# Six linear-attention layers: a leaky slope in one ScalarE instruction, and key sums taken by TensorE products

## The chip, the cores and the metric

The kernel runs on the 8 cores of one Trainium2 chip. Each core takes one of the 8 sequences of 256 tokens, 128 wide, and runs the whole network on it with all weights; nothing is exchanged. The metric is the device time of the slowest core in microseconds (us).

A core has five engines that run apart and meet at semaphores: TensorE (PE) multiplies matrices into PSUM, VectorE (DVE) and ScalarE (ACT) do elementwise work and can read PSUM, GpSimd (POOL) does elementwise work outside PSUM, SyncE (SP) issues the transfers.

## The reference

The network is attention, a feed-forward block, a second attention, the feed-forward block again, a third attention, a mixture of experts, then the block of six layers that the change touches, and the mixture of experts once more. The block, cut to what matters:

```python
def _linear_attn(q, k, v):
    q = jax.nn.softmax(q, axis=-1)
    k = jax.nn.softmax(k, axis=-2)          # over the tokens
    context = jnp.einsum('bhnd,bhne->bhde', k, v)
    return jnp.einsum('bhnd,bhde->bhne', q, context)
...
for i in range(DEPTH):                       # 6 layers, 8 heads of 16
    xn = _layernorm(x, ln1_w[i], ln1_b[i])
    q, k, v = xn @ wq[i], xn @ wk[i], xn @ wv[i]    # split into heads
    attn = _linear_attn(q, k, v)
    x = attn @ wo[i] + bo[i] + x
    xn = _layernorm(x, ln2_w[i], ln2_b[i])
    hdn = xn @ w1[i]                         # 128 -> 512
    hdn = jnp.where(hdn >= 0, hdn, LEAKY_SLOPE * hdn)   # slope 0.01
    x = hdn @ w2[i] + x
```

## The kernel before, in words

The program is written by hand as one instruction list for each engine, with a semaphore for every hand-over; no scheduler changes the order. A sequence is two tiles of 128 tokens (T = 2, t = 0 and 1). PSUM has eight banks. `claim` gives them out in turn and makes PE wait until the reader of the bank's last holder has counted its semaphore. All products are in fp32, and the profile shows two MATMUL records for each of them (a transpose is one record, a product against the 128x128 identity two). `keep_busy(o, n)` puts n such products of the identity on PE where it would otherwise stand idle.

One layer is `e_layer(l)`, written three times, for PE, DVE and ACT, in two halves.

**Attention half.** After the normed tokens are turned (L342) and scaled to `xnT` (ACT L1418 for tile 0, DVE L953 for tile 1), PE makes the keys transposed, with channels on the partitions and the 256 tokens along the row (`e_kT`), then queries and values. DVE takes each channel's negated maximum (`e_km`, L1333). ACT takes the exponential of the keys, `e_kTe`, and in the same instruction their sum over the tokens, `e_ks[:, 0:1]` (L1620). PE turns both key tiles back (L813); ACT copies tile 0 out of PSUM (L1630), DVE tile 1 (L1346), into `e_k`. Then PE forms values times keys (`e_c`), DVE masks it by head into `e_ctx`, PE multiplies it by `wo` into `e_m`, and ACT copies it out with the factor 1 / key sum for each row (L1633). DVE takes the reciprocal of the key sum (L1352) between the sums of the query exponentials (L1349) and their reciprocal (L1354). `q_over_sum(t)` divides query tile t by its sums, two instructions in a row on DVE behind `e_ctx`; PE turns each (`q_turn`, L825), then come `keep_busy` with 2 products and the two products of the half's output (`e_y`), which DVE adds to `z`. On PE the queue around it reads

```python
mm(o[:, 0:P], e_ctx[:, :], wo).then_inc(S("e_m_mm"), 1)
for t in range(T):
    q_turn(t)
...
keep_busy(sums[0], 2)
pe.wait_ge(S("e_m"), l + 1)
```

**Feed-forward half.** PE makes the 512 hidden channels in four chunks of 128 channels by 256 tokens (`up`, 8 products, 16 records). For each chunk ACT writes 0.01 times it from PSUM into `e_h` (L1640), and DVE then writes the maximum of PSUM and `e_h` back into `e_h` (a `tt` call, recorded at L879). PE multiplies by `w2` (8 products, 16 records), chunk 0 first, and waits for each chunk's semaphore `e_h`.

In the profile every product of the helper `mm` stands at L329, and every `tensor_tensor` of DVE at L879; they are told apart by the names of their tiles. `e_h`, `e_k`, `e_v` and `e_qe` lie in one buffer that the profile calls `probs`.

Of the kernel before, what the change touches and what calls it, by code (L numbers as in the profile page):

```python
# [91 lines left out]
def hybrid_program(nc, w, out):  # L92
    with ExitStack() as ctx:
        def sb(name, shape, dt=F32):
            return ctx.enter_context(nc.sbuf_tensor(name, shape, dt))
# [149 lines left out]
        e_qT = sb("e_qT", [P, SEQ])  # L245
        e_kTe = sb("e_kTe", [P, SEQ])
        e_km = sb("e_km", [P, 1])
        e_ks = sb("e_ks", [P, 2])
        e_ctx = sb("e_ctx", [P, P])
        e_m = sb("e_m", [P, P])  # L250

# [3 lines left out]
        def S(name):  # L255
            if name not in sems:
                sems[name] = ctx.enter_context(nc.semaphore(name))
            return sems[name]
# [8 lines left out]
        def claim(pe, name, sem, value, among=None):  # L267
            banks = among or ring["banks"]
            taken[banks] = taken.get(banks, -1) + 1
            b = banks[taken[banks] % len(banks)]  # L270
            if b in freed_by:
                pe.wait_ge(*freed_by[b])
            freed_by[b] = (S(sem), value)
            where[name] = b
            return ps[:, b, :]

        def bank(name):
            return ps[:, where[name], :]
# [48 lines left out]
        def _(pe):  # L327
# [465 lines left out]
            def e_layer(l):  # L793
# [23 lines left out]
                for t in range(T):  # L817
                    pe.wait_ge(S(f"e_k{t}"), l + 1)
                    last = mm(o[:, 0:P], e_v[:, t, :], e_k[:, t, :], t == 0, t == T - 1)
                last.then_inc(S("e_c_mm"), 1)  # L820

                def q_turn(t):
                    o = claim(pe, ("e_qT", l, t), f"e_qT{t}", l + 1)
# [39 lines left out]
        def _(dve):  # L863
# [8 lines left out]
            def marked(ins):  # L872

                own[0] += 1
                ins.then_inc(S("dve_own"), 1)
                return own[0]

            def tt(o, a, b, op):
                return dve.tensor_tensor(o, a, b, op)  # L879
# [438 lines left out]
            def e_layer(l, centered):  # L1318
# [28 lines left out]
                for t in range(T):  # L1347
                    dve.wait_ge(S("e_qexp"), T * l + t + 1)
                    last = dve.tensor_reduce(e_qm[:, 1, t, :], heads(e_qe[:, t, :]), X, ALU.add)  # L1349
                summed = marked(last)  # L1350
                dve.wait_ge(S("e_kexp"), l + 1)
                dve.reciprocal(e_ks[:, 1:2], e_ks[:, 0:1]).then_inc(S("e_krec"), 1)  # L1352
                dve.wait_ge(S("dve_own"), summed)
                link(dve.reciprocal(e_qm[:, 2, :, :], e_qm[:, 1, :, :]))  # L1354

                def q_over_sum(t):
                    tt(heads(e_qe[:, t, :]), heads(e_qe[:, t, :]), on_head(e_qm[:, 2, t, :]), ALU.mult)\
                        .then_inc(S("e_qn"), 1)
# [2 lines left out]
                dve.wait_ge(S("constants"), MADE["bd16"])  # L1361
                tt(e_ctx[:, :], bank(("e_c", l))[:, 0:P], bd16[:, :, :].rearrange("p h d -> p (h d)"), ALU.mult)\
                    .then_inc(S("e_ctx"), 1)
                for t in range(T):
                    q_over_sum(t)
                t = 0
                dve.wait_ge(S("e_qT_mm"), T * l + t + 1)
                dve.tensor_copy(e_qT[:, tile_cols(t)], bank(("e_qT", l, t))[:, 0:P]).then_inc(S(f"e_qT{t}"), 1)
# [7 lines left out]
                dve.wait_ge(S("e_zb"), l + 1)  # L1376
                tiled_apply(u + 1, sum_and_stats(u + 1, add("e_y", "e_y_mm")))
                ln_turned(u + 1, col(2), col(3))
                for c in range(NF):

                    dve.wait_ge(S("e_u_mm"), NF * l + c + 1)
                    dve.wait_ge(S("e_hs"), NF * l + c + 1)
                    tt(e_h[:, c, :], bank(("e_u", l, c))[:, 0:SEQ], e_h[:, c, :], ALU.max).then_inc(S("e_h"), 1)
                add = add("e_d", "e_d_mm")
                if l + 1 < DEPTH:
                    return sum_and_stats(u + 2, add)
# [23 lines left out]
        def _(act):  # L1410
# [204 lines left out]
            def e_layer(l):  # L1615
                u = LN_OF["E"] + 2 * l
                col = lambda kind: cols[:, kind * DEPTH + l:kind * DEPTH + l + 1]
                ln_out(u, col(0), col(1))
                act.wait_ge(S("e_kmax"), l + 1)
                act.activation(e_kTe[:, :], bank(("e_kT", l))[:, 0:SEQ], ACT.Exp, bias=e_km[:, :],  # L1620
                               accum_out=e_ks[:, 0:1]).then_inc(S("e_kexp"), 1)
                act.wait_ge(S("e_v_mm"), l + 1)
                act.activation(e_v[:, :, :].rearrange("p t f -> p (t f)"), bank(("e_v", l))[:, 0:SEQ], ACT.Copy)\
                    .then_inc(S("e_v"), 1)
                for t in range(T):
                    act.wait_ge(S("e_qsub"), T * l + t + 1)
                    act.activation(e_qe[:, t, :], e_qe[:, t, :], ACT.Exp).then_inc(S("e_qexp"), 1)
                    if t == 0:
                        act.wait_ge(S("e_k_mm"), T * l + 1)
                        act.activation(e_k[:, 0, :], bank(("e_k", l, 0))[:, 0:P], ACT.Copy).then_inc(S("e_k0"), 1)  # L1630
                act.wait_ge(S("e_m_mm"), l + 1)
                act.wait_ge(S("e_krec"), l + 1)
                act.activation(e_m[:, :], bank(("e_m", l))[:, 0:P], ACT.Copy, scale=e_ks[:, 1:2]).then_inc(S("e_m"), 1)  # L1633
                t = T - 1
                act.wait_ge(S("e_qT_mm"), T * l + t + 1)
                act.activation(e_qT[:, tile_cols(t)], bank(("e_qT", l, t))[:, 0:P], ACT.Copy).then_inc(S(f"e_qT{t}"), 1)
                ln_out(u + 1, col(2), col(3))
                for c in range(NF):
                    act.wait_ge(S("e_u_mm"), NF * l + c + 1)
                    act.activation(e_h[:, c, :], bank(("e_u", l, c))[:, 0:SEQ], ACT.Copy, scale=LEAKY)\  # L1640
                        .then_inc(S("e_hs"), 1)

            phase_a()
            ffn(0, "F")
# [227 lines left out]
```

## Time and profile before

| | us |
|---|---|
| median of 2 runs (217.56 and 217.80) | 217.68 |
| profiled execution | 218.13 |
| its span, core 0, the slowest | 216.4 |
| spans of the other cores | 212.7 to 216.3 |
| granted TensorE clock, all cores | 0.984 to 0.992 |

Busy time of core 0: PE 185.9 (86% of the span), DVE 141.5 (65%), ACT 91.3 (42%), POOL 55.9 (26%). The span is the time from the first to the last instruction; the 1.7 us between it and the profiled execution's time lie around the program. A share of 86% for PE holds the `keep_busy` products as well, so it doesn't say that PE's work sets the time: in each stretch one has to see which wait ends last.

### The profile page before, as it was taken

How to read it: one execution, taken by the hardware profiler on the slowest of the kernel's cores; microseconds unless marked ns; L12 is line 12 of the kernel's file. 1: busy time of each engine (PE TensorE's matmuls, PEld its weight loads, DVE VectorE, ACT ScalarE, POOL GpSimd, SP SyncE). 2: the span in 40 equal slices, each digit the busy share in tenths (PEclk: the TensorE clock that was granted, in tenths of full speed). 3: DMA queues.
4: the chain of work that ended last, by engine and by line, in shares of the span. 5: the costliest groups of instructions: out<-in, count | busy, mean ns of one | idle time of the engine just before them, and what ended most of it. 6: DMA issues, size and time to landing. Idle time of an engine off the chain costs nothing.

```text
span 216.4 us, 3855 instructions; the slowest of 8 cores (212.7 to 216.4 us)
## 1 busy us (share of the span) xinstructions
PE 185.9 (86%) x1341; PEld 157.3 (73%) x1341; DVE 141.5 (65%) x522; ACT 91.3 (42%) x238; POOL 55.9 (26%) x100
## 2 busy tenths in 40 slices
PE   6786999899798999999877977977977968978994
PEld 5675977798776777788756856856946957857893
DVE  2357559985646987556867567566666665765685
ACT  2341407722524899847531331331231231242671
POOL 3407421503531863102131031031021111111120
PEclk9998899999999999999999999999999999999999
DMA  4989991000000000000000000000000000000000
GB/s 85 335 282 322 355 321 68 2 3 2 0 3 0 0 0 3 5 0 0 3 0 0 0 5 0 0 0 5 0 0 3 2 0 0 3 0 0 2 3 24
DMA packets 1859, 9.92 MB, mean 46 GB/s; under 512 B 224, under 2 KB 880, under 8 KB 1456
## 3 DMA queue, kind: packets, MB, share of 16 engines
q1 hardware_dynamic: 1840, 9.67, 14.4%
q8 instruction: 11, 0.18, 0.3%
q14 instruction: 8, 0.07, 0.1%
HBM read 9.54 MB, written 0.13 MB: 45 GB/s over the span
## 4 chain that ended last, share of the span: by engine, by line
PE 50%; DVE 24%; issue 9%; ACT 8%; POOL 5%; DMA 2%; DVEq 0%; SPq 0%; POOLq 0%
PE ps L329 42%; POOL rstd L1723 3%; PE ps L342 3%; DVE st L910 3%; DVE z L879 3%; ACT xnT L1418 2%; DVE turns L879 2%; DVE d_comb L1281 2%; DMA x<-in_x 2%; ACT e_kTe L1620 2%; DVE xn L935 2%; DVE xn L938 1%; DVE e_km L1333 1%; DVE b_kmax L1083 1%; DVE values L879 1%
## 5 line engine op out<-in xcount | busy, mean ns | idle before, releaser
L329 PE MATMUL ps<-ident 128*128 128x128 f32 x328 | 44.8, 286 | 2.2 <-POOL ident L1665 1.6
L329 PEld LDWEIGHTS ps<-ident 128*128 128x128 f32 x328 | 41.6, 200 | 3.4 <-POOL ident L1665 1.6
L1723 POOL TENSOR_TENSOR rstd<-var_eps,neg_half 128x1 f32<-128x1 f32 (+1 forms) x26 | 14.5, 577 | 89.2 <-DVE var_eps L913 67.4
L1418 ACT ACTIVATE xnT<-ps,w_c 128x128 f32<-128x128 f32 x12 | 5.5, 457 | 40.4 <-PE ps L342 40.4
L342 PE MATMUL ps<-ident,xn 128*128 128x128 f32 x34 | 10.5, 320 | 11.9 <-DVE xn L935 7.3
L329 PE MATMUL ps<-xnT,w_e 128*128 128x128 f32 x120 | 17.1, 286 | 1.9 <-ACT xnT L1418 0.3
L329 PEld LDWEIGHTS ps<-xnT,w_e 128*128 128x128 f32 x120 | 14.7, 191 | 4.3 <-issue 3.8
L342 PEld LDWEIGHTS ps<-ident,xn 128*128 128x128 f32 x34 | 4.7, 143 | 17.5 <-DVE xn L935 7.2
L879 DVE TENSOR_TENSOR probs<-ps,probs 128x256 f32<-128x256 f32 x24 | 9.1, 421 | 6.9 <-ACT probs L1640 6.7
L879 DVE TENSOR_TENSOR z<-ps,z 128x128 f32<-128x128 f32 x24 | 6.8, 283 | 8.3 <-PE ps L329 8.3
L329 PE MATMUL ps<-w_e,probs 128*128 128x128 f32 x96 | 12.1, 280 | 0.0
L329 PEld LDWEIGHTS ps<-w_e,probs 128*128 128x128 f32 x96 | 11.2, 191 | 0.8
L1640 ACT ACTIVATE probs<-ps 128x256 f32<-128x256 f32 x24 | 8.5, 382 | 7.0 <-PE ps L329 6.5
L1442 ACT ACT_TABLE_LOAD x7 | 9.0, 1283 | 0.1
L953 DVE TENSOR_SCALAR xnT<-ps,w_c 128x128 f32<-128x128 f32 x12 | 4.9, 410 | 5.8 <-PE ps L342 5.8
L1416 ACT ACTIVATE xnT<-ps 128x128 f32<-128x128 f32 x5 | 1.4, 277 | 17.1 <-PE ps L342 17.1
L935 DVE TENSOR_SCALAR xn<-xn,rstd 128x128 f32<-128x128 f32 x22 | 6.3, 286 | 3.2 <-POOL rstd L1723 0.2
L329 PE MATMUL ps<-w_d,values 128*128 128x128 f32 x64 | 8.1, 275 | 0.0
L329 PEld LDWEIGHTS ps<-w_d,values 128*128 128x128 f32 x64 | 7.9, 192 | 0.2
L1765 POOL TENSOR_TENSOR c_km<-c_kc,quarter 128x1024 fp32r<-128x1024 f32 x3 | 5.6, 1893 | 4.9 <-DVE c_kc L1164 4.9
L879 DVE TENSOR_TENSOR probs<-ps,c_max 128x384 f32<-128x384 f32 (+1 forms) x12 | 6.8, 590 | 0.0
L1723 POOL TENSOR_TENSOR root<-var_eps,pos_half 128x4 f32<-128x4 f32 x2 | 2.2, 1097 | 17.6 <-DVE var_eps L898 17.6
(267 smaller groups left out, 442.4 us busy)
## 6 DMA issues: line engine op xcount, KB each, us to landing
w_e<-in_w_e SPq DMA_DIRECT2D x1, 2496.0 KB, 28.4
w_b<-in_w_b SPq DMA_DIRECT2D x1, 2112.0 KB, 12.3
w_e<-in_w_e SPq DMA_DIRECT2D x1, 1664.0 KB, 22.1
w_e<-in_w_e SPq DMA_DIRECT2D x1, 832.0 KB, 16.9
w_d<-in_w_d SPq DMA_DIRECT2D x1, 776.0 KB, 14.7
w_f<-in_w_f SPq DMA_DIRECT2D x1, 512.0 KB, 5.5
w_c<-in_w_c SPq DMA_DIRECT2D x1, 396.5 KB, 12.3
w_a<-in_w_a SPq DMA_DIRECT2D x1, 192.0 KB, 3.8
```

What stands on the lines that cost most here:

```text
L329: return pe.matmul(o, lhsT, rhs, start=start, stop=stop, skip_group_check=True)
L342: pe.transpose(o[:, 0:P], xn[:, t, :], ident[:, :]).then_inc(S("ln_T"), 1)
L879: return dve.tensor_tensor(o, a, b, op)
L910: return marked(dve.bn_stats(st[:, t, :], z[:, t, :]))
L935: dve.tensor_scalar(xn[:, t, :], xn[:, t, :], rstd[:, t:t + 1], None, ALU.mult).then_inc(S("ln_xn"), 1)
L953: last = dve.tensor_scalar(xnT[:, tile_cols(t)], o, w_col, b_col, ALU.mult, ALU.add)
L1281: return dve.tensor_reduce(d_comb[:, t, :], d_he[:, t, :].rearrange("p (e f) -> p f e", e=NE), X, ALU.add)
L1418: last = act.activation(xnT[:, 0:P], o, ACT.Identity, bias=b_col, scale=w_col)
L1442: act.activation(table_use[:, :], neg_half[:, 0, 0:1], function)
L1640: act.activation(e_h[:, c, :], bank(("e_u", l, c))[:, 0:SEQ], ACT.Copy, scale=LEAKY)\
L1723: return pool.tensor_tensor(o, a, half, ALU.pow)
L1765: pool.tensor_tensor(c_km[:, 4 * i:4 * i + 4, :], c_kc[:, i - 1, :].unsqueeze(1).to_broadcast([P, 4, SEQ]), quarter[:, :].unsqueeze(2).to_ ...
```

## The change

The leaky slope becomes one ScalarE instruction for each chunk, the activation Prelu with alpha 0.01, which reads PSUM and writes `e_h`; the four DVE maxima of a layer go. The key sum is no longer taken by the exponential's `accum_out`; PE takes it by products of the turned keys `e_k` (stationary) with a column of ones (one moving column), both tiles into one more PSUM bank, and DVE takes the reciprocal from there, between the two `q_over_sum` instructions.

```diff
@@ TensorE, e_layer, behind the products e_c
                 last.then_inc(S("e_c_mm"), 1)
+                o = claim(pe, ("e_ks", l), "e_krec", l + 1)
+                for t in range(T):
+                    last = mm(o[:, 0:1], e_k[:, t, :], ones[:, 0:1], t == 0, t == T - 1)
+                last.then_inc(S("e_ks_mm"), 1)
@@ VectorE, e_layer
                     last = dve.tensor_reduce(e_qm[:, 1, t, :], heads(e_qe[:, t, :]), X, ALU.add)
-                summed = marked(last)
-                dve.wait_ge(S("e_kexp"), l + 1)
-                dve.reciprocal(e_ks[:, 1:2], e_ks[:, 0:1]).then_inc(S("e_krec"), 1)
-                dve.wait_ge(S("dve_own"), summed)
+                link(last)
                 link(dve.reciprocal(e_qm[:, 2, :, :], e_qm[:, 1, :, :]))
...
-                for t in range(T):
-                    q_over_sum(t)
+                q_over_sum(0)
+                dve.wait_ge(S("e_ks_mm"), l + 1)
+                dve.reciprocal(e_krec[:, :], bank(("e_ks", l))[:, 0:1]).then_inc(S("e_krec"), 1)
+                q_over_sum(1)
...
-                for c in range(NF):
-
-                    dve.wait_ge(S("e_u_mm"), NF * l + c + 1)
-                    dve.wait_ge(S("e_hs"), NF * l + c + 1)
-                    tt(e_h[:, c, :], bank(("e_u", l, c))[:, 0:SEQ], e_h[:, c, :], ALU.max).then_inc(S("e_h"), 1)
@@ ScalarE, e_layer
-                act.activation(e_kTe[:, :], bank(("e_kT", l))[:, 0:SEQ], ACT.Exp, bias=e_km[:, :],
-                               accum_out=e_ks[:, 0:1]).then_inc(S("e_kexp"), 1)
+                act.activation(e_kTe[:, :], bank(("e_kT", l))[:, 0:SEQ], ACT.Exp, bias=e_km[:, :])\
+                    .then_inc(S("e_kexp"), 1)
...
-                act.activation(e_m[:, :], bank(("e_m", l))[:, 0:P], ACT.Copy, scale=e_ks[:, 1:2]).then_inc(S("e_m"), 1)
+                act.activation(e_m[:, :], bank(("e_m", l))[:, 0:P], ACT.Copy, scale=e_krec[:, :]).then_inc(S("e_m"), 1)
...
-                    act.activation(e_h[:, c, :], bank(("e_u", l, c))[:, 0:SEQ], ACT.Copy, scale=LEAKY)\
-                        .then_inc(S("e_hs"), 1)
+                    act.activation(e_h[:, c, :], bank(("e_u", l, c))[:, 0:SEQ], ACT.Prelu, alpha=LEAKY)\
+                        .then_inc(S("e_h"), 1)
```

On DVE, in the attention half of a layer, from the copy of the second key tile to the copy of the first query tile, stood before:

```order
L1346 COPY probs<-ps 128x128 [waits e_k_mm]
L1349 TENSOR_REDUCE e_qm<-probs 128x8 [waits e_qexp] x2
L1352 RECIPROCAL e_ks<-e_ks 128x1 [waits e_kexp]
L1354 RECIPROCAL e_qm<-e_qm 128x16 [waits dve_own]
L879 TENSOR_TENSOR e_ctx<-ps,bd 128x128 [waits constants,e_c_mm,dve_own]
L879 TENSOR_TENSOR probs<-probs,e_qm 128x128 x2
L1368 COPY e_qT<-ps 128x128 [waits e_qT_mm]
```

and stands now:

```order
L1350 COPY probs<-ps 128x128 [waits e_k_mm]
L1353 TENSOR_REDUCE e_qm<-probs 128x8 [waits e_qexp] x2
L1355 RECIPROCAL e_qm<-e_qm 128x16 [waits dve_own]
L883 TENSOR_TENSOR e_ctx<-ps,bd 128x128 [waits constants,e_c_mm,dve_own]
L883 TENSOR_TENSOR probs<-probs,e_qm 128x128
L1367 RECIPROCAL e_krec<-ps 128x1 [waits e_ks_mm]
L883 TENSOR_TENSOR probs<-probs,e_qm 128x128
L1371 COPY e_qT<-ps 128x128 [waits e_qT_mm]
```

The reciprocal of the key sum moved from ahead of the query reciprocal to between the two divisions of the queries, and waits for PE.

On PE, at the same place, from values times keys to the half's output products, stood before:

```order
L329 MATMUL ps<-probs 128x128 [waits e_k0,e_v,ln_xT0]
L329 MATMUL ps<-probs 128x128 [waits e_k1]
L329 MATMUL ps<-w_e,e_ctx 128x128 [waits e_ctx,ln_xT1]
L825 MATMUL ps<-ident,probs 128x128 [waits e_qn,e_kexp]
L825 MATMUL ps<-ident,probs 128x128 [waits e_qn,e_qsub]
L329 MATMUL ps<-ident 128x128 [waits e_v,e_qsub]
L329 MATMUL ps<-ident 128x128
L329 MATMUL ps<-e_m,e_qT 128x128 [waits e_qT0,e_m]
```

and stands now:

```order
L329 MATMUL ps<-probs 128x128 [waits e_k0,e_v,ln_xT0]
L329 MATMUL ps<-probs 128x128 [waits e_k1]
L329 MATMUL ps<-ones,probs 128x1 [waits ln_xT1]
L329 MATMUL ps<-ones,probs 128x1
L329 MATMUL ps<-w_e,e_ctx 128x128 [waits e_ctx,e_kexp]
L829 MATMUL ps<-ident,probs 128x128 [waits e_qn,e_qsub] x2
L329 MATMUL ps<-ident 128x128 [waits e_k0,e_v]
L329 MATMUL ps<-ident 128x128
L329 MATMUL ps<-e_m,e_qT 128x128 [waits e_qT0,e_m]
```

Two one-column products came in ahead of `e_m`'s product; the bank that each later claim gets is one further on, so the waits for freed banks name other readers.

On DVE, in the feed-forward half, stood before:

```order
L953 TENSOR_SCALAR xnT<-ps,w_c 128x128 [waits ln_T]
L879 TENSOR_TENSOR probs<-ps,probs 128x256 [waits e_hs,e_u_mm] x4
L879 TENSOR_TENSOR z<-ps,z 128x128 [waits e_d_mm]
L910 BN_STATS st<-z 128x6 [waits z_sum]
L879 TENSOR_TENSOR z<-ps,z 128x128 [waits e_d_mm]
```

and stands now:

```order
L957 TENSOR_SCALAR xnT<-ps,w_c 128x128 [waits ln_T]
L883 TENSOR_TENSOR z<-ps,z 128x128 [waits e_d_mm]
L914 BN_STATS st<-z 128x6 [waits z_sum]
L883 TENSOR_TENSOR z<-ps,z 128x128 [waits e_d_mm]
L910 BN_AGGR mv<-st 128x2 [waits dve_own]
```

The four maxima are gone. On ACT the order and the count of instructions are as before, the seven table loads among them and at the same places; in the six layers there is none.

## Rows read from the trace of the kernel before

**Rows 1.** The page: span, and busy us (share) of each engine.
```profile
span 216.4 us, 3855 instructions; the slowest of 8 cores (212.7 to 216.4 us)
PE 185.9 (86%) x1341; PEld 157.3 (73%) x1341; DVE 141.5 (65%) x522; ACT 91.3 (42%) x238; POOL 55.9 (26%) x100
```

**Rows 2.** One line's instructions: durations in ns min/median/max, first and last start.
```profile
L1620 ACT ACTIVATE e_kTe<-ps,e_km x6: 473/473/474, 112.6 to 191.3; 128x256 f32<-128x256 f32 x6
```

**Rows 3.** Chain that ended last, second layer: start us, us, what.
```profile
131.75 0.81 PE ps L329 x6
...
135.90 3.59 PE ps L329 x28
```

**Rows 4.** Timeline, feed-forward half, second layer: start us, us, engine, what.
```profile
137.65 0.28 PE L329 MATMUL ps<-xnT,w_e 128*128 128x128 f32 x1
137.90 0.35 PE L329 MATMUL ps<-w_e,probs 128*128 128x128 f32 x1
...
132.60 1.73 PE L329 MATMUL ps<-ident 128*128 128x128 f32 x14
...
136.84 0.38 ACT L1640 ACTIVATE probs<-ps 128x256 f32<-128x256 f32 x1 [1.09 <-PE ps L329]
...
137.33 0.42 DVE L879 TENSOR_TENSOR probs<-ps,probs 128x256 f32<-128x256 f32 x1 [1.12 <-ACT probs L1640]
```

**Rows 5.** Timeline, PE, the same place in the sixth layer.
```profile
198.87 2.02 PE L329 MATMUL ps<-xnT,w_e 128*128 128x128 f32 x16
...
200.87 2.02 PE L329 MATMUL ps<-w_e,probs 128*128 128x128 f32 x16
```

**Rows 6.** Timeline of ACT in the same layer, all four chunks.
```profile
136.84 1.50 ACT L1640 ACTIVATE probs<-ps 128x256 f32<-128x256 f32 x4 [1.09 <-PE ps L329]
```

**Rows 7.** The page's and the lines' groups: busy us, mean ns.
```profile
L1442 ACT ACT_TABLE_LOAD x7 | 9.0, 1283 | 0.1
...
L1449 ACT ACTIVATE turns<-ps 128x256 f32<-128x256 f32 x8 | 3.0, 383 | 4.1 <-PE ps L329 3.9
...
L879 DVE TENSOR_TENSOR probs<-ps,probs 128x256 f32<-128x256 f32 x24 | 9.1, 421 | 6.9 <-ACT probs L1640 6.7
```

**Rows 8.** Timeline, attention half, second layer, ACT and PE.
```profile
128.36 0.47 ACT L1620 ACTIVATE e_kTe<-ps,e_km 128x256 f32<-128x256 f32 x1 [1.49 <-DVE e_km L1333]
128.73 0.19 ACT L1620 ACTIVATION_READ_ACCUMULATOR e_kTe<-ps,e_km 128x1 f32 x1
...
129.07 0.48 PE L813 MATMUL ps<-ident,e_kTe 128*128 128x128 f32 x2 [0.31 <-ACT e_kTe L1620]
...
130.12 0.39 PE L329 MATMUL ps<-probs 128*128 128x128 f32 x2
...
131.04 0.46 PE L329 MATMUL ps<-w_e,e_ctx 128*128 128x128 f32 x2 [0.53 <-DVE e_ctx L879]
131.34 0.41 PE L825 MATMUL ps<-ident,probs 128*128 128x128 f32 x2
...
132.09 0.68 PE L329 MATMUL ps<-e_m,e_qT 128*128 128x128 f32 x4
```

**Rows 9.** Timeline, attention half, second layer, DVE.
```profile
129.80 0.47 DVE L1349 TENSOR_REDUCE e_qm<-probs 128x8 f32<-128x128 f32 x2
130.19 0.15 DVE L1352 RECIPROCAL e_ks<-e_ks 128x1 f32<-128x1 f32 x1
130.30 0.25 DVE L1354 RECIPROCAL e_qm<-e_qm 128x16 f32<-128x16 f32 x1
130.60 0.29 DVE L879 TENSOR_TENSOR e_ctx<-ps,bd 128x128 f32<-128x128 f32 x1
130.81 0.48 DVE L879 TENSOR_TENSOR probs<-probs,e_qm 128x128 f32<-128x128 f32 x2
```

**Rows 10.** Timeline: one-column products of the first feed-forward block, and their reader.
```profile
25.07 0.36 PE L329 MATMUL ps<-ones,turns 128*128 128x1 f32 x2
...
25.47 0.22 DVE L1050 TENSOR_SCALAR f_r<-ps 128x1 f32<-128x1 f32 x2 [0.90 <-PE ps L329]
```

More of the change, by code:

```diff
@@ L247, in hybrid_program @@
         e_km = sb("e_km", [P, 1])
-        e_ks = sb("e_ks", [P, 2])
+        e_krec = sb("e_krec", [P, 1])
         e_ctx = sb("e_ctx", [P, P])
```

## The prediction
> **What bounds the kernel now.** I read the page first. PE is busy for 86% of the span and DVE for 65% [rows 1], but PE's share contains filler products, so it settles nothing; the layer has to be read wait by wait. The one line that each layer runs once, the key exponential, starts at 112.6 us in the first layer and at 191.3 us in the sixth [rows 2]: a layer takes (191.3 - 112.6) / 5 = 15.74 us, six take 94 us, and 1 us of the whole is 0.17 us in each layer. The change touches nothing outside them. The chain that ended last tells on whom a layer hangs at the two places of the change. In the feed-forward half it is PE without a break, 28 records from 135.90 us [rows 3]; neither ACT nor DVE stands in it there. In the attention half the chain comes to PE with 6 records from 131.75 us [rows 3], which are filler products and the two output products behind them. So a faster ACT or DVE helps only where PE stands still for them. The timeline shows these places to a hundredth of a us. I give numbers of the second layer.
>
> **Edit 1, the slope.** PE lays its records down one every (1.73 - 0.28) / 13 = 0.112 us when nothing is missing (14 fillers from 132.60 us, the last 0.28 long [rows 4]). Between the last record of `up` (137.65 us) and the first of the product with `w2` (137.90 us) lie 0.25 us [rows 4], so PE lost 0.14 us there. What it waited for: ACT writes 0.01 times chunk 0 from 136.84 for 0.38 us, DVE takes the maximum from 137.33 for 0.42 us and ends at 137.75 [rows 4], and PE starts 0.15 us behind that. An engine's end and PE's start lie that far apart elsewhere too: the masking on DVE ends at 130.89 [rows 9], its product starts at 131.04 [rows 8]. The sixth layer shows the same join: last record of `up` at 198.87 + 2.02 - 0.28 = 200.61, next at 200.87 us [rows 5], 0.26 us between them. With one ACT instruction, chunk 0 is ready at 136.84 + 0.38 + 0.15 = 137.37 us, ahead of the 137.65 + 0.11 = 137.76 us at which PE could take it. The other chunks have room: if Prelu costs what Copy does, ACT ends chunk 3 at 136.84 + 1.50 = 138.34 us [rows 6], and PE first wants it ten records on, at 137.76 + 1.12 = 138.88 us. Gain: **0.14 us** a layer, and no more, since PE then runs through. Of the four maxima, 4 x 0.42 = 1.7 us of DVE time a layer [rows 7], 1.5 us were hidden behind PE anyway; they cost nothing and give nothing. DVE's next task waits for PE.
>
> What does Prelu cost? No row shows one. Gelu on the same form, PSUM to `turns`, takes 383 ns [rows 7], Copy the same 0.38 us [rows 4]; the function didn't matter there. I take 0.38 us; the ends are 0.38 and, for a slope chosen in a second pass, twice that.
>
> Here a rule speaks against the change. DVE needs 421 ns for a 128x256 maximum that reads PSUM [rows 7], ACT 0.38 us to copy the same chunk [rows 4]. The Trainium skill, "ScalarE: Activation LUTs", Rules for kernel authors, says to use VectorE and not ScalarE for relu, max or mul, since VectorE is up to about three times as fast per element in bf16. By that rule the slope would stand on the wrong engine and the edit would lose; for fp32 out of PSUM this trace doesn't agree with it.
>
> **Edit 2, the exponential without its sum.** The key exponential ends at 128.36 + 0.47 = 128.83 us, and a second instruction, the read of the accumulator, at 128.73 + 0.19 = 128.92 us; PE's turns start at 129.07 us, 0.15 us behind the read [rows 8]. Without the read they start **0.09 us** earlier. Does this get through? The turned keys, their copies, the sums on DVE (129.80 to 130.27) and the query reciprocal (130.30) follow in one chain. The old reciprocal, 0.15 us at 130.19 [rows 9], lay in a pause: the query reciprocal waits for the sums, not for it, so taking it out gives nothing. `e_ctx` moves from 130.60 to 130.51 us with everything ahead of it.
>
> **Edit 3, two one-column products.** They stand on PE behind values times keys, whose last record starts at 130.12 + 0.39 - 0.28 = 130.23 us [rows 8], after edit 2 at 130.14. The nearest rows are the same kind of product in the first block: two records from 25.07 us take 0.36 us [rows 10], so 0.11 us apart and 0.25 us long. Four records start from 130.25 to 130.59 and the last ends at 130.84 us. PE would stand idle then until 130.95 us, the new start of `e_m`'s product (131.04 now, with 0.53 us of idle ahead of it [rows 8]). Cost on PE: nothing; that idle time is the cover.
>
> **Edit 4, the moved reciprocal.** DVE starts an instruction about 0.08 us before the one ahead ends (`e_ctx` 130.60 for 0.29 us, next at 130.81 [rows 9]). New times: first division 130.72, reciprocal 130.92 us. It has its products: ended 130.84, and a reader starts 0.04 us behind that (25.07 + 0.36 = 25.43, reader at 25.47 [rows 10]), so 130.88 us, 0.04 us to spare. The reciprocal delays the second division by its 0.15 us less the overlap of 0.08, about 0.08 us (two small readers of PSUM together take 0.22 us [rows 10], so 0.07 apart). The second division then starts at 131.00 us; now it starts at 130.81 + 0.48 - 0.28 = 131.01. And it is on the chain: it ends at 131.29, PE turns it from 131.34 + 0.41 - 0.30 = 131.45 us [rows 8], and the fillers and the output product (132.09) stand behind that turn in PE's queue. `e_m` wins 0.09 us, but PE doesn't come to use it. So edits 2 to 4 together give 0.00 to 0.01 us a layer. The bounds: 0.09 gained if the second division isn't what PE goes by; 0.10 lost if the reciprocal takes as long as the 16-column one (0.25 us [rows 9]) or its products come 0.1 us late.
>
> **Sum.** 6 x (0.14 + 0.00) = 0.84 us, with the hundredth about 0.87. The profiled execution took 218.13 us, 1.7 us of it around the span of 216.4 [rows 1]; it becomes 217.28 us, 0.39% less. On the median of 217.68 that is **216.8 us**. The two runs behind the median differ by 0.24 us.
>
> **The rivals.**
> *Prelu is slow (slower than before).* If it lasts D, ACT ends chunk 3 at 136.84 + 3 (D - 0.10) + D, since back to back ACT starts the next instruction 0.10 before the end of the one ahead (128.83 and 128.73 [rows 8]), and PE takes it 0.15 us later. Chunk 3 is taken now at 137.90 + 1.12 = 139.02 us. The sides meet at D = 0.58 us; at twice Copy's, 0.77 us, PE starts chunk 3 at 139.77, 0.75 us late, 4.5 us in six layers: 222.2 us. For it: no row of Prelu. Against it: Gelu's row. Chance 0.04.
> *The key sums come late or the reciprocal is long.* Edits 2 to 4 lose up to 0.10 us a layer: 216.8 + 0.6 = 217.4 us. For it: only 0.04 us to spare. Chance 0.14.
> *The saved read gets through.* 0.09 us a layer more: 216.3 us. For it: `e_m` and the first query tile are really earlier; against it: the order of PE's queue. Chance 0.10.
> *The join isn't a wait for DVE.* If PE loses the 0.14 us to the change of operands or to the instruction that waits, nothing comes of edit 1: 217.7 us. Against it: the hand-over time of 0.15 fits exactly. Chance 0.10.
> *Prelu needs another table.* A load takes 1283 ns [rows 7]; two a layer would give 12 x 1.28 = 15.4 us, 232 us. The order of the changed program has no load in the layers. Chance 0.01. The Trainium skill, "ScalarE: Activation LUTs", What ACT_TABLE_LOAD costs, adds a drain and gives about 2.66 us for a switch, by which it would be an estimated 32 us.
>
> **How the numbers follow.** The forecast has 0.61. Its own range is 216.5 to 217.1 us with the scatter of runs. To hold 8 in 10 the range takes in both neighbours in the attention half and the join without gain: **216.1 to 217.9 us**. Faster by over 2% would need 4.35 us, 0.73 us a layer, five times what PE stands still at the join: 0.01. Slower by over 2% are the slow Prelu near its upper end and the table: 0.02. Within 2%, about what a measurement of this kernel can tell from no change: 0.97.
>
> **What would show it.** Edit 1: the two records at the join 0.11 us apart, Prelu at 0.38 us. Edit 2: no accumulator read, PE's turns 0.15 us behind the exponential's end. Edit 3: idle time on PE still ahead of `e_m`'s product. Edit 4: the reciprocal 0.20 us behind the first division's start, the second 0.07 behind it; the output product as far behind the key exponential's start as now (132.09 - 128.36 = 3.73 us). A layer: 15.60 us instead of 15.74. The prediction is wrong if a layer differs by more than 0.1 us from that, above all if PE's turn of the second query tile waits longer than 0.15 us behind its division.

## The result

The changed kernel takes 216.21 us (median of 12 runs, 215.10 to 216.75) against 217.72 us before (11 runs). The ratio is 0.9933, 95% interval 0.9914 to 0.9953: 1.0 to 1.9 us less, and within the 2% that the prediction counted as no change. The forecast was 216.8 us, 0.87 us less. The range of 216.1 to 217.9 us held the time, but the gain is 1.5 us, and that the time fell inside the range is in part luck: the traces below show two gains larger than forecast and one loss that nobody forecast. In some executions of every kernel the cores of one die have a lower granted clock and the time is some per cent longer; the times compared here leave them out.

The page of the changed kernel, span and busy us of each engine, answers to [rows 1]:

```profile
span 215.1 us, 3849 instructions; the slowest of 8 cores (210.7 to 215.1 us)
PE 186.8 (87%) x1365; PEld 159.3 (74%) x1365; DVE 132.7 (62%) x498; ACT 91.2 (42%) x232; POOL 56.2 (26%) x100
```

PE has its 24 new records (four a layer), DVE lost 24 instructions and 8.8 us of work, ACT the six accumulator reads. DVE's 8.8 us against 1.5 us of gain are the first lesson: most of the work that went had been hidden behind PE.

The key exponential, once a layer, on core 2 (duration min/median/max in ns, first and last start; answers to [rows 2]):

```profile
L1618 ACT ACTIVATE e_kTe<-ps,e_km x6: 474/474/474, 112.7 to 190.3; 128x256 f32<-128x256 f32 x6
```

(190.3 - 112.7) / 5 = 15.52 us a layer instead of 15.74. Taken one by one, from exponential to exponential, the five intervals of this core are 15.43, 15.79, 15.44, 15.44 and 15.46 us; in the kernel before all five are 15.73 to 15.75. A layer gained 0.30 us, twice the forecast, and one layer, the same on all eight cores, gave 0.35 us back. The interval repeats to 0.02 us from core to core (the third aside: 15.50 to 15.59 us on four cores, 15.44 on the others), while the start of the first layer lies anywhere from 108.2 to 112.7 us (before: 109.0 to 112.6). So the layer intervals, not the times, settle what follows; a difference of 0.3 us in all drowns in that start.

**The join in the feed-forward half**, where PE goes from `up` to the product with `w2`. Timeline of PE and ACT in the fourth layer of core 2 (start us, us):

```profile
168.48 0.39 PE L329 MATMUL ps<-xnT,w_e 128*128 128x128 f32 x2
168.71 0.28 PE L329 MATMUL ps<-w_e,probs 128*128 128x128 f32 x1
...
168.71 1.95 PE L329 MATMUL ps<-w_e,probs 128*128 128x128 f32 x16
...
167.79 1.50 ACT L1638 ACTIVATE probs<-ps 128x256 f32<-128x256 f32 x4 [1.09 <-PE ps L329]
```

The last record of `up` starts at 168.48 + 0.39 - 0.28 = 168.59, the next at 168.71 us: 0.11 apart before rounding, against 0.25 in [rows 4]. And the 16 records from there on take 1.95 us; those of [rows 5] took 2.02. That second difference, 0.07 us, is in no term of the prediction. Prelu takes as long as Copy did:

```profile
L1638 ACT ACTIVATE probs<-ps 128x256 f32<-128x256 f32 x24 | 8.6, 383 | 7.0 <-PE ps L329 6.5
```

(the groups by line: busy us, mean ns, idle before). So the rule weighed in the prediction (the Trainium skill, "ScalarE: Activation LUTs", Rules for kernel authors: relu and max to VectorE) finds no support here, for fp32 read from PSUM: 383 ns on ScalarE against 421 ns on VectorE [rows 7].

**The attention half**, timeline of the fourth layer of core 2, where the exponential starts at 159.40 us:

```profile
159.40 0.47 ACT L1618 ACTIVATE e_kTe<-ps,e_km 128x256 f32<-128x256 f32 x1 [1.49 <-DVE e_km L1337]
...
160.02 0.43 PE L813 MATMUL ps<-ident,e_kTe 128*128 128x128 f32 x2 [0.22 <-ACT e_kTe L1618]
...
161.30 0.50 PE L329 MATMUL ps<-ones,probs 128*128 128x1 f32 x4
161.55 0.29 DVE L883 TENSOR_TENSOR e_ctx<-ps,bd 128x128 f32<-128x128 f32 x1
161.76 0.28 DVE L883 TENSOR_TENSOR probs<-probs,e_qm 128x128 f32<-128x128 f32 x1
161.96 0.16 DVE L1367 RECIPROCAL e_krec<-ps 128x1 f32<-128x1 f32 x1
161.99 0.46 PE L329 MATMUL ps<-w_e,e_ctx 128*128 128x128 f32 x2 [0.19 <-DVE e_ctx L883]
162.04 0.27 DVE L883 TENSOR_TENSOR probs<-probs,e_qm 128x128 f32<-128x128 f32 x1
...
162.60 0.29 DVE L1371 COPY e_qT<-ps 128x128 f32<-128x128 f32 x1 [0.29 <-PE ps L829]
...
163.00 0.52 PEld L329 LDWEIGHTS ps<-e_m,e_qT 128*128 128x128 f32 x4
163.10 0.62 PE L329 MATMUL ps<-e_m,e_qT 128*128 128x128 f32 x4
```

Counted from the exponential's start, as in [rows 8, 9]: PE's turns 0.62 (0.71 before), the last one-column product ends at 2.40 (forecast 2.48), `e_ctx` 2.15 (2.24), second division 2.64 (2.65; forecast 2.64), output product 3.70 (3.73, and 3.73 forecast). All this is as forecast to 0.03 us, but for the one-column products: they start on time, and the four records take 0.50 us and not 0.59. And the four records of the output product take 0.62 us instead of the 0.68 of [rows 8]. The same 0.07 us again, in the place where nothing was to be gained.

In the kernel before, the copy of the first query tile and the weight loads (PEld) of the same product stood so, in its second layer (exponential at 128.36):

```profile
131.65 0.29 DVE L1368 COPY e_qT<-ps 128x128 f32<-128x128 f32 x1 [0.35 <-PE ps L825]
...
132.05 0.52 PEld L329 LDWEIGHTS ps<-e_m,e_qT 128*128 128x128 f32 x4
```

Both times the first load starts 0.11 us behind the copy's end: at 3.69 before, at 3.60 us now. The product's first record starts 0.04 behind that load before, and 0.10 now. What this means is told with the last of the attention experiments.

**The one long layer.** DVE in the second layer, its first addition to `z`, core 2:

```profile
132.73 0.29 DVE L883 TENSOR_TENSOR z<-ps,z 128x128 f32<-128x128 f32 x1 [1.07 <-PE ps L329]
133.06 0.29 DVE L914 BATCH_NORM_STATS2 st<-z 128x6 f32<-128x128 f32 x1
```

In the other layers of the same kernel, and in the one before, the idle time ahead of it is 0.71 us:

```profile
163.60 0.29 DVE L883 TENSOR_TENSOR z<-ps,z 128x128 f32<-128x128 f32 x1 [0.71 <-PE ps L329]
```

DVE has a separate instruction there that waits for the products. In the second layer it ends on time; the addition starts 0.40 us behind its end instead of 0.04.

### The profile page after: what moved, and what is told of

Read it like the earlier page. It is cut to its first block, busy times and chain, and to the rows that moved or that the text cites. A ratio compares the mean times of both kernels' runs of the same rounds, so it can differ in the third digit from the quotient of the medians.

```text
span 215.1 us, 3849 instructions; the slowest of 8 cores (210.7 to 215.1 us)
## 1 busy us (share of the span) xinstructions
PE 186.8 (87%) x1365; PEld 159.3 (74%) x1365; DVE 132.7 (62%) x498; ACT 91.2 (42%) x232; POOL 56.2 (26%) x100
## 4 chain that ended last, share of the span: by engine, by line
PE 50%; DVE 24%; issue 9%; ACT 8%; POOL 5%; DMA 2%; DVEq 0%; SPq 0%; POOLq 0%
PE ps L329 41%; POOL rstd L1721 3%; PE ps L342 3%; DVE st L914 3%; DVE z L883 3%; ACT xnT L1416 2%; DVE turns L883 2%; DVE d_comb L1285 2%; DMA x<-in_x 2%; DVE xn L939 2%; DVE xn L942 1%; ACT e_kTe L1618 1%; DVE e_km L1337 1%; DVE b_kmax L1087 1%; DVE values L883 1%
## 5 line engine op out<-in xcount | busy, mean ns | idle before, releaser
L914 DVE BATCH_NORM_STATS2 st<-z 128x6 f32<-128x128 f32 x22 | 6.5, 294 | 0.4
```

The source lines that it names most:

```text
L914: return marked(dve.bn_stats(st[:, t, :], z[:, t, :]))
```

## The experiments

All numbers are layer intervals and times from the key exponential's start, read from the traces. The theories: **1**, a wait of PE costs 0.07 us beyond its length, since the first record behind it is followed by the next after 0.18 us and not 0.11, and this makes up what the prediction missed (its numbers came true, its wording did not: see "The reciprocal behind both divisions"); **2**, the 0.35 us of the second layer hang on the position in DVE's program. The rival to 1 is the prediction's own sum.

### The slope edit alone

```diff
 kernel before
-    four maxima on DVE
-    act.activation(e_h[:, c, :], ..., ACT.Copy, scale=LEAKY).then_inc(S("e_hs"), 1)
+    act.activation(e_h[:, c, :], ..., ACT.Prelu, alpha=LEAKY).then_inc(S("e_h"), 1)
```

> Only the slope edit, the key sums stay as before. Theory 1: at the join PE lost 0.21 us and not 0.14, since after a wait the first product's second record comes 0.18 us behind the first and not 0.11. The join's records are then 0.11 and 0.11 us apart, a layer takes 15.74 - 0.21 = 15.53 us, six give 1.3 us, less what a stall of DVE elsewhere takes. The output product of the attention half stays at 3.73 us behind the key exponential's start, its second record 0.18 behind. Rival, the prediction's own term: 0.14 us a layer, 15.60 us; what else the change gained would then lie in the attention half.

Ratio 0.9914 (0.9896 to 0.9931). Layers 15.53 us, the second 15.89, the last interval 15.65, on all cores. Timeline of PE, fourth layer of core 0:

```profile
159.61 0.68 PE L329 MATMUL ps<-e_m,e_qT 128*128 128x128 f32 x4
165.28 1.95 PE L329 MATMUL ps<-w_e,probs 128*128 128x128 f32 x16
```

The 0.07 is gone behind the join and still there in the output product: theory 1's 15.53 us, not 15.60. The stall of the second layer comes with this edit alone; its addition has 1.07 us of idle time too. The last interval, 0.12 us over the others, holds a second late instruction. DVE, core 0 (exponential at 171.42):

```profile
173.66 0.29 DVE L879 TENSOR_TENSOR e_ctx<-ps,bd 128x128 f32<-128x128 f32 x1
174.05 0.49 DVE L879 TENSOR_TENSOR probs<-probs,e_qm 128x128 f32<-128x128 f32 x2
```

The first division starts 0.39 us behind `e_ctx`, on all cores, where the other layers have 0.21. (The ratio is no better than that of the whole change: the intervals overlap, and the whole change's layers are 0.09 us shorter.)

### The key sums alone

```diff
 changed kernel
-    act.activation(e_h[:, c, :], ..., ACT.Prelu, alpha=LEAKY).then_inc(S("e_h"), 1)
+    act.activation(e_h[:, c, :], ..., ACT.Copy, scale=LEAKY).then_inc(S("e_hs"), 1)
+    four maxima on DVE
```

(The wait between PE and DVE runs over an older semaphore, `a_v`, in place of a new one.)

> Only the key sums by products and the moved reciprocal, the slope stays in two instructions. Theory 1: the output product's first record comes 0.03 us earlier (3.70), its second 0.11 behind it and not 0.18, so that 0.09 us a layer are gained: 15.65 us, 0.5 us in all. Rival, the prediction's own term: 0.00 to 0.01 us a layer, 15.73 us.

Ratio 0.9982 (0.9965 to 1.0), by which alone the edit can't be told from no change. Layers 15.65 to 15.66 us (a single one 15.68), but the third interval 15.79 to 15.81 on six cores and 15.72 on a seventh. The output product and the join, fourth layer of core 0:

```profile
161.18 0.62 PE L329 MATMUL ps<-e_m,e_qT 128*128 128x128 f32 x4
166.92 2.02 PE L329 MATMUL ps<-w_e,probs 128*128 128x128 f32 x16
```

The reverse picture. By the intervals, which the cores agree on, the edit gives 0.09 us a layer, of which 0.03 is an earlier first record and 0.06 to 0.07 the narrower gap. With the slope's 0.21 it makes the 0.30 of the changed kernel: the two edits add up.

### The saved accumulator read alone

```diff
 kernel before
-    act.activation(e_kTe[:, :], ..., ACT.Exp, bias=e_km[:, :], accum_out=e_ks[:, 0:1])
+    act.activation(e_kTe[:, :], ..., ACT.Exp, bias=e_km[:, :])
-    dve.reciprocal(e_ks[:, 1:2], e_ks[:, 0:1])
+    dve.reciprocal(e_ks[:, 1:2], ones[:, 0:1])
```

> The kernel before, but the key exponential has no accumulator and DVE's reciprocal stays in its old place, on a column of ones: the division by the key sums is left out. It shows the saved read alone. Theory 1 (a wait costs PE 0.07 us beyond its length): the copy of the first query tile is ready 0.09 us earlier, PE has to wait for it, first record at 3.64 us, second 0.18 behind it: 3.82, a layer 15.65 us, as much as with the sums by products. Rival (the wide gap of the output product has nothing to do with a wait): second record at 3.75 us, a layer 15.58 us.

One execution was profiled. Layers 15.65 to 15.67 us on all cores. First record of the output product at 3.64, second at 3.82, a gap of 0.18: theory 1's numbers. So the read that went gives by itself all that the key-sum edit gives. The moved reciprocal, though it delays PE's second turn, takes nothing of it back: the output product's first record is later with it (3.70), its second record is not.

### One filler product instead of two

```diff
 changed kernel
-    keep_busy(sums[0], 2)
+    keep_busy(sums[0], 1)
```

> The changed kernel with one filler product instead of two ahead of the output products. Theory 1 (a wait costs PE 0.07 us beyond its length): PE reaches the output product 0.22 us earlier, waits for the copy of the first query tile, takes the first record at 3.64 us and the second 0.18 us behind, at 3.82 as in the changed kernel: 15.44 us a layer, no gain. Rival (the filler only delays): second record at 3.75, 15.38 us a layer, 0.4 us in all.

Ratio 0.9932 (0.991 to 0.9953). Layers 15.43 to 15.45 us (second 15.79), as in the changed kernel. The output product on core 0, fourth layer (exponential at 157.86):

```profile
161.49 0.68 PE L329 MATMUL ps<-e_m,e_qT 128*128 128x128 f32 x4
```

The first record comes 0.07 us earlier (3.63), the second at the old time (3.82). PE came early, had to wait, and the wide gap came back, as theory 1 has it.

### The reciprocal behind both divisions

```diff
 changed kernel
     q_over_sum(0)
+    q_over_sum(1)
     dve.wait_ge(S("e_ks_mm"), l + 1)
     dve.reciprocal(e_krec[:, :], ...)
-    q_over_sum(1)
```

> The changed kernel with the reciprocal of the key sums behind both divisions instead of between them. The prediction's term: the reciprocal delays the second division by 0.08 us. It should start at 2.56 us instead of 2.64, PE turn the second query tile at 3.00 instead of 3.055 and reach the output product at 3.64, just when the copy of the first tile is there. Gain 0.06 us a layer (15.38 us) if PE doesn't notice the wait, nothing (second record at 3.82, 15.44 us) if it does and pays the 0.07. Rival (e_m's copy on ACT now waits for the reciprocal): e_m's copy starts later than 3.09 us and the layer takes longer than 15.44.

Ratio 0.993 (0.9914 to 0.9946). The second division starts at 2.56, PE's second turn at 3.00, and nothing comes of it: output product at 3.63 to 3.68, its second record at 3.82 (the third layer of four cores aside), layers 15.43 to 15.45 us (second 15.79, third up to 15.52). The prediction's 0.08 for the reciprocal was right as a duration and off the path.

This kernel also tells what the 0.07 is. PE and its weight loads, fourth layer of core 0 (exponential at 157.70):

```profile
160.84 0.68 PE L329 MATMUL ps<-ident 128*128 128x128 f32 x4
...
161.30 0.52 PEld L329 LDWEIGHTS ps<-e_m,e_qT 128*128 128x128 f32 x4
...
161.36 0.65 PE L329 MATMUL ps<-e_m,e_qT 128*128 128x128 f32 x4
```

The last filler starts at 160.84 + 0.68 - 0.28 = 161.24 us and the product 0.11 to 0.12 behind it: PE doesn't stand still at all. Yet the second record comes at 161.36 + 0.65 - 0.28 - 2 x 0.11 = 161.51, 0.15 behind the first. In most layers of this kernel the gap is 0.18 without any idle time of PE, and so it is in the kernel before, where the product stands 0.11 behind the last filler. So the 0.07 is not the price of a wait. What holds at the output product and at the join, in every kernel here, is that the second record starts 0.22 us behind the first weight load (0.215 to 0.221 at full clock). Where PE runs on, the loads are 0.11 us ahead of their records, and the gap is 0.11. Where the load itself had to wait for a hand-over, the first record can follow it after 0.03, but the second load comes 0.11 behind the first and the second record 0.11 behind that. The part that PE gains by the early first record it doesn't keep. In the changed kernel the first load still goes by the copy of the first query tile, 3.49 + 0.11 = 3.60, and the second record stands at 3.82 with one filler, with two, and with the reciprocal in either place.

### The one-column products made twice

```diff
 changed kernel
     o = claim(pe, ("e_ks", l), "e_krec", l + 1)
+    for t in range(T):
+        mm(o[:, 0:1], e_k[:, t, :], ones[:, 0:1], t == 0, t == T - 1)
     for t in range(T):
         last = mm(o[:, 0:1], e_k[:, t, :], ones[:, 0:1], t == 0, t == T - 1)
```

> The changed kernel with the two one-column products made twice, 4 more records on PE ahead of e_m's product. It measures the room that the key sums have. They end at 2.40 us behind the key exponential's start, and DVE reads them from 2.56. With 0.45 us more the sums are there at 2.87, the second division starts at 2.95 instead of 2.64, and e_m's product, ready to go at 2.59, waits for PE until about 2.46, so not at all. Theory: PE turns the second query tile 0.3 us later, the output product follows 0.31 us later, a layer takes 15.44 + 0.31 = 15.75 us. Rival (PE's idle time hides the products whatever their number): 15.44 us.

One execution was profiled; core 0, fourth layer (exponential at 159.93):

```profile
161.82 0.95 PE L329 MATMUL ps<-ones,probs 128*128 128x1 f32 x8
...
162.81 0.17 DVE L1369 RECIPROCAL e_krec<-ps 128x1 f32<-128x1 f32 x1 [0.24 <-PE ps L329]
162.90 0.27 DVE L885 TENSOR_TENSOR probs<-probs,e_qm 128x128 f32<-128x128 f32 x1
...
163.96 0.61 PE L329 MATMUL ps<-e_m,e_qT 128*128 128x128 f32 x4
```

DVE now waits for the sums, the second division starts at 2.97, the output product at 4.03, and a layer takes 15.76 us where nothing else disturbs it (expected 15.75). The mechanism of the second rival is real: 0.45 us more of these products cost 0.32 us a layer, all that the change gains. The changed kernel has 2.56 - 2.44 = 0.12 us to spare (the sums end at 2.40, a reader could start 0.04 behind that), not the 0.04 forecast. The second and third layers of some cores took far longer, up to 16.8 us; that is told below.

### A slower slope

```diff
 changed kernel
+    act.activation(w_f[:, c * SEQ:(c + 1) * SEQ], bank(("e_u", l, c))[:, 0:SEQ], ACT.Copy)
     act.activation(e_h[:, c, :], bank(("e_u", l, c))[:, 0:SEQ], ACT.Prelu, alpha=LEAKY)
```

> The changed kernel with an ACT copy of each chunk into an unused buffer ahead of its Prelu, so that a chunk occupies ACT for 0.56 us instead of 0.28 to 0.38 and is ready 0.66 us after its start. It tests the first rival's arithmetic. Theory: chunks 0 and 1 are still in time; chunk 3 is ready 0.46 us after PE wants it, and with the 0.07 us that a wait costs beyond its length a layer takes 15.44 + 0.53 = 15.97 us, more than the 15.74 of the kernel before. Rival (ACT is hidden behind PE in any case): 15.44 us.

Layers 15.88 us on six cores (the second 16.23, two single ones of the others 15.93 and 16.02), 0.14 us more than before the change. The forecast was 15.97. ACT and PE, fourth layer of core 0:

```profile
168.90 0.45 ACT L1640 ACTIVATE probs<-ps 128x256 f32<-128x256 f32 x1
...
167.95 2.39 PE L330 MATMUL ps<-w_e,probs 128*128 128x128 f32 x16
```

The product with `w2` starts on time and stretches from 1.95 to 2.39 us, 0.44, since chunk 3 is ready only at 169.35. Of the 0.09 us by which the forecast was too high, this shows: the record of chunk 3 starts at 169.41 us, 0.06 behind the recorded end of its Prelu and not 0.15. So the first rival, a slow Prelu, stood on sound arithmetic: ACT is hidden only up to a point, and this is past it. The Prelu row of 383 ns decided against it. (Cores 6 and 7 had a granted clock of 0.90 and 0.89 and are left out.)

### Extra instructions on DVE: 36, 8, 6 and 19

```diff
 changed kernel, DVE, first layer's feed-forward half, where DVE has nothing to do
     ln_turned(u + 1, col(2), col(3))
+    if l == 0:
+        for i in range(36):       # 8, 6, 19
+            dve.memset(d_pad[:, i:i + 1], 0.0)
```

> The changed kernel with 36 small memsets on DVE in the first layer's feed-forward half, where DVE has nothing to do for 3 us. In the changed kernel one layer, the second, takes 15.79 us on all cores against 15.44, as DVE's first addition to z starts 0.40 us behind the instruction that waits for it instead of 0.04. Theory 2 (the stall hangs on the instruction's position in DVE's program, as a block of code ends there): it moves 36 instructions ahead, into the memsets, and the second layer takes 15.44 us; 0.35 us less in all. Rival (it hangs on what the second layer does there, its bias or weights): the second layer stays at 15.79 us.

Ratio 0.9922 (0.9905 to 0.994). The second interval is 15.43 to 15.45 us on every core; the addition to `z` has its 0.71 us of idle time again:

```profile
130.56 0.29 DVE L884 TENSOR_TENSOR z<-ps,z 128x128 f32<-128x128 f32 x1 [0.71 <-PE ps L330]
```

So it isn't what the second layer computes or loads.

> The changed kernel with 8 small memsets on DVE in the first layer's feed-forward half instead of 36. Theory 2 (the stall of DVE sits at a position of its program): it now falls 8 instructions earlier in the second layer, between the second sum of the query exponentials and their reciprocal, which starts 0.3 to 0.4 us late; the addition to z has its usual 0.04 us behind the waiting instruction. That place is on the chain too, so the second layer takes 15.7 to 15.8 us. Rival (any extra instruction ahead removes it): the second layer takes 15.44 us and no gap shows.

The second interval is 15.43 to 15.44 us on every core, and no gap shows at the place forecast. Theory 2 in its first form, by position alone, fell. Counted in DVE's records, waiting instructions included, the late addition of the changed kernel has 315 ahead of it. With 8 memsets that place falls on the query reciprocal, which is on time; with 36 it falls on a memset, which starts 0.19 us behind the one ahead on all cores, where its neighbours have 0.01 to 0.03, and DVE has nothing else to do there. The old place lies right behind a separate instruction that waits; neither of these does. That is theory 2b, and it names places.

> The changed kernel with 6 small memsets on DVE in the first layer's feed-forward half. 8 and 36 of them removed the stall of 0.35 us, though by position alone 8 should have moved it. Theory 2b (the stall shows only where a block of DVE's code ends right behind an instruction that waits at the head of DVE's queue): 6 memsets put the block's end behind the wait ahead of e_ctx. e_ctx then starts 0.3 us or more behind that wait instead of 0.04, and the second layer takes 15.7 to 15.8 us. Rival (any extra instruction removes it): 15.44 us.

The second interval is 15.79 to 15.80 us on seven cores (the eighth, core 3, had a granted clock of 0.90 in that layer and took 16.60). Core 0, second layer:

```profile
125.76 0.25 DVE L1356 RECIPROCAL e_qm<-e_qm 128x16 f32<-128x16 f32 x1
126.47 0.29 DVE L884 TENSOR_TENSOR e_ctx<-ps,bd 128x128 f32<-128x128 f32 x1 [0.47 <-PE ps L330]
...
128.52 0.29 DVE L884 TENSOR_TENSOR z<-ps,z 128x128 f32<-128x128 f32 x1 [0.71 <-PE ps L330]
```

The stall sits ahead of `e_ctx`, 0.36 us late, and the addition to `z` is free of it.

> The same with 19 memsets. Theory 2b: the block's end falls behind the waiting instruction ahead of the scaling of xn by rstd in the second layer's first normalisation, which then starts 0.3 us or more behind it instead of 0.05: the first layer, counted from key exponential to key exponential, takes 15.7 to 15.8 us, the second 15.44. Rival (any extra instruction removes it): both 15.44 us.

The first interval is 15.62 to 15.63 us, the second 15.43 to 15.44. Core 0, first layer:

```profile
121.71 0.48 DVE L940 TENSOR_SCALAR xn<-xn,rstd 128x128 f32<-128x128 f32 x2 [0.49 <-POOL rstd L1725]
```

Again at the place named, 0.40 us behind the waiting instruction; only 0.19 us of it reach the interval, less than the forecast (15.7 to 15.8 us), since the second tile's scaling had been waiting for POOL anyway. In the changed kernel, in the slope edit alone and in the ones with 6, 19 and 36, the instruction that comes late always has 315 DVE records ahead of it. The late division of the slope edit has 443 ahead of it, 128 more, and in the kernel before the record in that place is late as well, on all cores and by the same 0.18 us, in a feed-forward half where it costs nothing. That such a place is an end of a block of code is the theory's reading of it: shown are the fixed positions, and that the full 0.35 us comes only where a waiting instruction stands right ahead.

> The changed kernel with 8 memsets on DVE in the first layer, timed. All layers at 15.44 us except where PE stalls for 0.1 us in one of them; 6 x 0.30 = 1.8 us less than before, ratio 0.9917, against 0.9933 of the changed kernel. It may not be told from the changed kernel by its time alone.

The kernel before took 218.0 to 230.9 us beside it, so this timing gives no ratio. Its trace repeats that of the kernel with 8 above: all intervals 15.43 to 15.45 us except the third, 15.44 to 15.59. With the one of 36 these versions have the shortest layers, 15.46 us in the mean of all cores against 15.52 of the changed kernel and 15.74 before; that they are faster than the changed kernel by time is not shown.

## Why the prediction was right, and where it was not

- **The prediction's own sign.** It called itself wrong if a layer differed by more than 0.1 us from 15.60. On core 2 all five intervals do: four are 15.43 to 15.46 us and one is 15.79; only their mean, 15.52, is within. The total came into the range since the errors run against each other: without the long second layer, 6 x 0.30 = 1.8 us less would be 215.9 us, below it.
- **What bounds a layer.** Right: the maxima were hidden but for the join, and 8.8 us of DVE work gave hardly more than a us.
- **Edit 1, the join.** The mechanism was right, its size off: 0.21 us instead of 0.14. The step that failed is the term "PE lost 0.14 us there": it priced the hand-over by the distance between two records, 0.25 less 0.11, and left out that the record after next is late too, 0.18 instead of 0.11, since the weight loads have lost their lead. The join's row in [rows 5], 2.02 us for 16 records, could have told it: 15 x 0.112 + 0.275 is 1.95.
- **Prelu as Copy.** Right: 383 ns.
- **Edit 2, the read.** Right: PE's turns 0.09 us earlier.
- **Edit 3, the products.** Right: hidden in PE's idle time, which shrank from 0.53 to 0.19 us. They were done 0.08 us earlier than forecast, and had 0.12 us to spare and not 0.04.
- **Edit 4 and "together 0.00 to 0.01 us".** Wrong: 0.09. The second division came at 2.64 us as forecast. The step that failed is that PE goes by its queue at the output product. That holds for the product's first record, which moved by 0.03. The second goes by the first weight load, and this by the copy of the first query tile: both moved by the whole 0.09 of the saved read. It is the third rival, the saved read that gets through, in its amount and in its reason.
- **Not in the sum at all:** the stall, 0.35 us once, and a loss on PE in the third layer of four cores. On three of them, 0.15 us, the first filler stands 0.28 us behind the second turn instead of 0.14; on the fourth, 0.06 us, the product of `e_m` comes 0.07 late. The same filler is late by 0.13 us or more on some cores of most kernels with the key sums by products, and on none of the kernel before. With one filler product it is late on seven cores and costs nothing, as PE waits behind it anyway. The cause stays open; it wasn't tried.
- **The sum.** 6 x (0.21 + 0.09) = 1.8, less 0.35 and up to 0.15: 1.3 to 1.45 us by the layers, against 1.5 (1.0 to 1.9) measured and 0.87 forecast. Two terms were too small, by 0.07 and 0.08 us a layer, and one loss of 0.35 us was missing.
- **The rivals.** Late key sums (0.14 chance) did not come; the doubled products show that 0.45 us more of them would have cost 0.32 a layer. The saved read that gets through (0.10 chance) is what happened in the attention half. The join that is no wait for DVE is refuted by the 0.21 us of the slope edit, the slow Prelu by its 383 ns, and the extra table load by the page, which has seven loads as before.

## What to carry to other kernels

Price a hand-over to PE by the whole burst behind it, not by the gap ahead of it: compare the burst's length with its count of records times the steady distance, and look at the weight loads (PEld), since a record can start on time and the next one still be late. Here PE's queue and the hand-over of the first query tile ended within 0.1 us of each other: letting PE come earlier gave nothing, and making the copy earlier gave all of it, though PE's first record hardly moved. And where a change alters how many instructions an engine runs, compare the layers one by one: one that is longer than its twins on all cores is a matter of position, which a few instructions in idle time can move.

## What the runs showed of the hardware

**The restart of PE.** In a burst of fp32 products, the weight loads and the records both come every 0.11 us, the loads 0.11 us ahead. When the first load had to wait for a hand-over, its record can follow it after 0.03 us, and then the next record comes 0.18 us later: output product 0.68 and 0.62 us for 4 records, product with `w2` 2.02 and 1.95 us for 16. In both cases the second record starts 0.22 us behind the first load.

**A stall of 0.35 us on DVE** behind a waiting instruction at one position of its program. The Trainium skill, "Runtime: NRT & Kernel Launch", Instruction fetch mechanics, says that an engine's code is refilled in blocks of 256 instructions, and that the cost of crossing such an end is "mostly hidden". If the place is such an end, which no run here shows, the runs agree with "mostly": with 8 and 36 extra instructions no layer is longer, with 0, 6 and 19 it is 0.35 to 0.36 us at the place.

**The clock under doubled products.** With four more records a layer PE's granted clock fell for some us in the second and third layers of several cores. Core 0, stretches by layer (PE busy, PEld, DVE, ACT, POOL, then the granted clock):

```profile
110.70:126.50 15.80, 13.56 (x104) 11.90 (x104) 8.80 (x42) 4.42 (x13) 3.19 (x6) 1.00 0.00 1
126.50:143.30 16.80, 15.06 (x104) 13.40 (x103) 8.72 (x41) 4.42 (x13) 2.86 (x5) 0.90 0.01 1
143.30:159.90 16.60, 14.96 (x104) 13.44 (x104) 8.78 (x42) 4.42 (x13) 2.86 (x5) 0.90 0.00 0
159.90:175.70 15.80, 13.56 (x104) 11.90 (x104) 8.80 (x41) 4.42 (x14) 2.86 (x5) 1.00 0.01 1
```

```profile
131.86 2.42 PE L329 MATMUL ps<-ident 128*128 128x128 f32 x14
...
139.00 1.73 PE L329 MATMUL ps<-ident 128*128 128x128 f32 x14
```

The second pair of rows is two groups of 14 fillers in the second layer, the first in part at the lower clock, the second wholly at the full one; records at the lower clock lie 0.21 us apart instead of 0.11, the lower of PE's two levels, 1.2 GHz for 2.4. On this core it cost 0.7 to 0.8 us in each of the two layers, beyond the stall of 0.35 that the second has anyway. This version shows it in the second layer of five cores at about the same place, the one with 6 extra DVE instructions in one core; one execution of each can't say that the products caused it.
